# Upper-triangle loads in column chunks of 512, and the degree multiply moved to ScalarE

**Trace summary.** How to read it: one execution, slowest core, us unless ns; L and a number is a source line. 1 busy time by engine, 2 the same in 40 slices (tenths; PEclk the granted TensorE clock), 3 DMA queues, 4 the chain that set the end, 5 groups by cost and what they waited for, 6 DMA issues and landing times.

```text
span 178.2 us, 3109 instructions; the slowest of 8 cores (175.8 to 178.2 us)
## 1 busy us (share of the span) xinstructions
PE 152.7 (86%) x848; PEld 70.0 (39%) x848; DVE 104.7 (59%) x396; ACT 62.0 (35%) x206; POOL 17.8 (10%) x28
## 2 busy tenths in 40 slices
PE   0273887997997989999999999999999999999920
PEld 0251353553553443453333433333243436356610
DVE  3789978998779697376600471660058076007854
ACT  0675458897687948131200021100110120012100
POOL 2053111011105315400000000000000000000000
PEclk9997599999999999999999999999999999999985
DMA  4899999999999989999940000000000000000111
GB/s 70 262 335 323 326 322 336 313 339 314 307 324 316 269 88 343 311 343 333 310 149 1 0 0 4 0 0 0 0 0 0 4 2 0 0 4 2 49 40 29
DMA packets 12064, 27.46 MB, mean 154 GB/s; under 512 B 1808, under 2 KB 5136, under 8 KB 12048
## 3 DMA queue, kind: packets, MB, share of 16 engines
q1 hardware_dynamic: 12048, 27.27, 49.8%
HBM read 26.74 MB, written 0.52 MB: 153 GB/s over the span
## 4 chain that ended last, share of the span: by engine, by line
PE 57%; SPq 24%; DMA 10%; DVE 4%; issue 2%; ACT 1%; DVEq 0%; ACTq 0%
PE acc L426 43%; SPq L316 14%; SPq L314 10%; DMA k_upper<-upper 10%; PE gates L426 4%; PE turned L408 4%; PE acc L387 3%; PE turned L371 1%; DVE x_residual L698 1%; PE acc L390 1%; PE turned L406 1%; DVE k_upper L764 0%; DVE gates L681 0%; DVE k_upper L638 0%; DVE k_upper L734 0%
## 5 line engine op out<-in xcount | busy, mean ns | idle before, releaser
L426 PE MATMUL acc<-adjacency,k_upper 128*64 128x512 f32 (+1 forms) x384 | 77.1, 558 | 0.1
L426 PEld LDWEIGHTS acc<-adjacency,k_upper 128*64 128x64 f32 x384 | 27.0, 137 | 45.9 <-issue 43.3
L734 DVE SCALAR_TENSOR_TENSOR k_upper<-turned,k_upper 128x64 f32<-128x64 f32 x48 | 7.6, 220 | 43.3 <-PE turned L408 43.1
L491 ACT ACTIVATE gates<-gates 128x512 f32<-128x512 f32 (+3 forms) x40 | 20.4, 528 | 13.9 <-PE gates L360 13.9
L638 DVE SCALAR_TENSOR_TENSOR k_upper<-k_upper,gates 128x512 f32<-128x512 f32 (+3 forms) x40 | 23.5, 603 | 2.0 <-ACT gates L491 1.6
L628 DVE TENSOR_TENSOR k_upper<-k_upper,adjacency 128x512 f32<-128x512 f32 (+3 forms) x37 | 22.6, 627 | 3.0 <-DMA k_upper<-upper 2.9
L501 ACT ACTIVATE adjacency<-turned 128x256 f32<-128x256 f32 (+1 forms) x64 | 23.1, 383 | 1.4 <-PE turned L371 1.4
L390 PE MATMUL acc<-k_upper,degree_h 128*64 128x512 f32 (+3 forms) x80 | 22.2, 561 | 0.0
L371 PE MATMUL turned<-ident,k_upper 128*128 128x128 f32 x120 | 19.1, 284 | 1.9 <-ACT adjacency L501 1.0
L360 PE MATMUL gates<-u_right,u_left 128*128 128x512 bf16 (+3 forms) x40 | 13.8, 378 | 8.0 <-DVE k_upper L638 7.4
L509 ACT ACTIVATE product_out<-acc 128x512 f32<-128x512 f32 (+1 forms) x8 | 4.5, 566 | 45.3 <-PE acc L426 43.3
(11 more groups left out here) (69 smaller groups left out, 107.2 us busy)
## 6 DMA issues: line engine op xcount, KB each, us to landing
adjacency<-upper SPq DMA_DIRECT2D x10, 512.0 KB, 13.5
k_upper<-upper SPq DMA_DIRECT2D x10, 512.0 KB, 15.4
adjacency<-lower SPq DMA_DIRECT2D x8, 512.0 KB, 12.2
adjacency<-upper SPq DMA_DIRECT2D x2, 448.0 KB, 12.9
k_upper<-upper SPq DMA_DIRECT2D x2, 448.0 KB, 14.3
adjacency<-lower SPq DMA_DIRECT2D x2, 448.0 KB, 11.3
adjacency<-upper SPq DMA_DIRECT2D x2, 384.0 KB, 14.7
k_upper<-upper SPq DMA_DIRECT2D x2, 384.0 KB, 16.3
```

What stands on the lines that cost most here:

```text
L426: m = nc.tensor.matmul(acc_of(n)[a * C:(a + 1) * C, :], h[l][:, j * C:(j + 1) * C], Wt[:, j, c * CH + k0 * P:c * CH + k1 * P], start=(j == ...
L491: nc.scalar.activation(gates[:, u % GATES, 0:n], gates[:, u % GATES, 0:n], ACT.Sigmoid).then_inc(gated, 1)
```

**Starting point.**

| | us |
|---|---|
| median of 3 runs | 181.55 (180.41 to 182.18) |
| the profiled execution, its own time | 180.28 |
| its span on the slowest core (core 6) | 178.2 |
| spans of the other cores | 175.8 to 177.9 |
| PE busy | 152.7 (86%) |
| VectorE busy | 104.7 (59%) |
| ScalarE busy | 62.0 (35%) |
| DMA, mean over the span | 153 GB/s |

**Task.**

```python
# x: 8 x 2048 x 64, adj: 8 x 2048 x 2048, float32
h = relu(layernorm(x))
Ws = 0.5 * (adj + adj^T)
K = Ws * sigmoid(U @ U.T)              # U: 2048 x 16
d = rsqrt(max(K.sum(-1), 1e-12))
x = x + w_scale * ((K * d[:, None] * d[None, :]) @ h)
g = relu(layernorm(x))
for l in range(3):
    y = adj^T @ (g @ W[l]) + b[l] + g
    g = relu(layernorm(y) * gamma[l] + beta[l])
out = x + g
```

**Patch.** Before, a block row of the first eight came in two pieces (up to column 1024, and the rest), and one of the last eight in one. After it, each block row comes in pieces cut at columns 512, 1024, 1536 and 2048: 40 pieces for 24, each loaded twice as before and laid out piece by piece in HBM. Each unit waits for its own piece. The multiply of `degree_h` by the node scale, with its maximum with 0, goes from VectorE to ScalarE, as a Relu with a scale per partition. The small bound of the degree on VectorE is written as another instruction, and the orders of TensorE, VectorE and ScalarE are new.

```diff
 def upper_pieces(N):
     T = N // P
-    return [(m, lo, hi) for m in range(T) for lo, hi in
-            (((m * P, N // 2), (N // 2, N)) if m < T // 2 else ((m * P, N),))]
+    cuts = [[N // 2, N] if m < 0 else range(N // 4, N + 1, N // 4) for m in range(T)]
+    ends = [[hi for hi in cuts[m] if hi > m * P] for m in range(T)]
+    return [(m, lo, hi) for m in range(T) for lo, hi in zip([m * P] + ends[m], ends[m])]
...
-    TENSOR_ORDER = ("gggggtgggt01tgggttg01tgggtgt01gtttgtgtg01gttttgggt10ggt01gtgtgt10gtgtttgt10gtggt"
-                    "tgt010gtggt10tgtt000001l11111")
-    VECTOR_ORDER = ("vmammmasbmatmaammasbmatmaammasbmatmaammasbmtaamammsabmatmasbmatammasbmtaammsabam"
-                    "tmaamsmbasmbtataammmasbsmtabasmtmbsbatsbtmsbtt")
-    SCALAR_ORDER = ("qssssusessssesseeesessesseseeseseseseessesesseesesseeseesseeseesesseesseseeees")
+    TENSOR_ORDER = ("gggggtggt01ggttgtgttg10gtgtggtt10tgtggt10ggtgttggtt10ggtg01gtgt01gtgtttg10gtgtgt"
+                    "tgt101gtggt00gttt000001l11111")
+    VECTOR_ORDER = ("vmmammasbmamamaamsbammaammaasmmbamamsbaammaamasmmbaammsabmaamsbmamamsabmaammasma"
+                    "sbmbaamammsbsabammsabmsabmssbb")
+    SCALAR_ORDER = ("qssssssudeessseesdseesessesdeseesdseseessesedsseeedsssdeseessedesseeseedsdsseees"
+                    "dsedsesedeeddd")
...
-        w_in = [[sem(f"row_in_{m}_{q}") for q in range(2 if m < SPLIT_ROWS else 1)] for m in range(T)]
+        w_in = [[sem(f"row_in_{m}_{q}") for q in range(sum(row == m for row, _, _ in UPPER))] for m in range(T)]
...
-            return w_in[m][c // 2 if m < SPLIT_ROWS else 0]
+            return w_in[m][[lo <= first_tile(m, c) * P < hi for row, lo, hi in UPPER if row == m].index(True)]
...
+            def times_degree(n):            # on ScalarE
+                act.wait_ge(scale_made, n + 1)
+                mine = dh[:, n * C:(n + 1) * C]
+                nc.scalar.activation(mine, mine, ACT.Relu, scale=scale[:, n:n + 1]).then_inc(dh_made, 1)
...
-                nc.vector.scalar_tensor_tensor(out=deg_var[:, n:n + 1], in0=deg[:, n:n + 1], scalar=2.0 * DEG_EPS,
-                                               in1=x_var[:, n:n + 1], op0=ALU.max, op1=ALU.mult).then_inc(deg_made, 1)
+                nc.vector.tensor_scalar(deg_var[:, n:n + 1], deg[:, n:n + 1], 2.0 * DEG_EPS, x_var[:, n:n + 1],
+                                        ALU.max, ALU.mult).then_inc(deg_made, 1)
...
-            def times_degree(n):            # on VectorE
-                dve.wait_ge(scale_made, n + 1)
-                mine = dh[:, n * C:(n + 1) * C]
-                nc.vector.scalar_tensor_tensor(out=mine, in0=mine, scalar=0.0, in1=scale[:, n:n + 1].broadcast_to([P, C]),
-                                               op0=ALU.max, op1=ALU.mult).then_inc(dh_made, 1)
```

More of the change, by code:

```diff
@@ L65, in adjacency_mixer @@
     LAST = [UNITS.index((m, NC - 1)) for m in range(T)]
-    SPLIT_ROWS = HT
+    UPPER = upper_pieces(N)
     def first_tile(m, c):
@@ L304, in rows_of @@
                 return src[at:at + P * w].rearrange("(p w) -> p w", w=w)
-            UPPER = upper_pieces(N)
             LOWER = lower_pieces(N)
@@ L534, in _ @@
                     turn_to_sbuf(i)
+                elif kind == "d":
+                    times_degree(i)
                 elif kind == "q":
@@ L830, in _ @@
                     bound_degree(i)
-                elif kind == "t":
-                    times_degree(i)
                 else:
```

**Predicted.** The prediction took the loads to set the pace up to about 63 us, with the last landing and the layers unchanged; a backlog smaller by some 0.8 us gave 181.55 - 0.8 = 180.7 us, range 178.4 to 183.4.

**After the run.** New time over old: 1.0108, so slower.

The changed kernel takes 182.69 us (median of 15 runs, 182.20 to 183.95), the kernel before 180.88 us (median of 15, 180.14 to 182.65): the ratio is 1.0108, with a 95% interval of 1.0089 to 1.0127. A ratio is estimated from all of them and can differ by up to 0.2% from the quotient of the two medians. The profiled execution has a span of 181.4 us on its slowest core, core 7, beside 178.2 us.

A forecast was written before the change was run, and what follows sets the result against it.

The forecast's parts named there:

- the change moves no byte, so the last landing stays: Loading stretch: pieces halved, bytes the same, so the last upper piece still lands near 63 us.
- counter-case: Loading stretch: ScalarE waits in order for GpSimd's node scale, or smaller pieces load more slowly; 2 us lost give 183.6 us.
- the last upper piece: End of the loads: the chain of waits down SyncE's issues was said to end with its landing at 63.21 us.
- What finer pieces should return, earlier starts: Units of 512 columns wait for 256 KB twice, not 512 KB; small return, as VectorE's load waits were 2.9 us in all.
- the gain at the start: Kernel start: next to nothing, since VectorE reaches its first product at 13.56 us, after GpSimd added the first unit at 11.0.
- The price of the multiply on ScalarE: 16 degree multiplies at an estimated 0.25 us each: 4 us on ScalarE, some 3 of them in the loading stretch.
- ScalarE at over 90% of the loading stretch: Between 26 and 62 us: ScalarE, with 5.35 us left, takes some 3 us of multiplies and is then over 90% busy.
- The other part of the fear: ScalarE waits in order for GpSimd's node scale and holds back gates and evictions; part of the 2 us loss case.
- the prediction's hope that a freer VectorE would give time back: VectorE sheds 3.5 us of multiplies and 1.6 us of waits; with fewer load waits, the backlog shrinks some 0.8 us.
- The layers did not change: The three layers after the loads run on TensorE with no load in their way; expected to stay unchanged.
- The issues on SyncE: 80 issues for 48, at 0.4 to 0.7 us each: about 50 us, just inside the 60.

**Why the prediction was wrong.**

The forecast was 180.7 us, a gain of 0.8 us on the 181.55 us of three runs, too small to be told from nothing, with a chance of 0.22 for slower by over 1%. The kernel became 1.8 us slower, by medians 180.88 to 182.69 us, a ratio of 1.0108. The time lies inside the range of 178.4 to 183.4; the direction was missed.

**The main cause is the shorter packet.** Each load of an upper piece moves 128 packets, one for each partition and as long as its contiguous run: 4096 bytes for 1024 columns, 2048 for 512. Cutting the pieces at 512 columns makes 10240 packets of the upper triangle out of 6144, of the same bytes. At a DMA share of 0.98 to 1.01 in both kernels, the loading stretch runs at 297 to 304 GB/s where it ran at 315 to 319. With the finer pieces alone the kernel took 182.3 us for 179.78, a ratio of 1.0123. With nothing changed but the packets of the wide pieces, halved inside the same 48 loads, it took 182.96 us for 179.85, a ratio of 1.0153. With the pieces put back and the rest of the change kept it took 180.55 us for 179.78, a ratio of 1.0036. From the mean time and size of a packet in the two kernels, 131.8 ns for 2.65 KB and 84.8 ns for 1.63 KB, a packet costs 9.8 ns beside its bytes; 4096 more of them over 16 engines are 2.5 us, an estimate. The last landing, a median over eight cores of one execution, was measured 2.6 us later. That the two are so close is in part luck. The landing moved 1.7 us with the finer pieces alone, 1.35 us with the halved packets in 48 loads, and 3.95 us between old and new pieces under the new orders, and the landings on the cores of one execution spread over some 3 us. TensorE's clock is not the cause: its granted clock has a mean of 0.976 over the eight cores before and 0.979 after.

**The step that failed first: the change moves no byte, so the last landing stays.** The prediction priced the loads by their bytes and the issues by their number, and gave the packet no price. It named slower loading of smaller pieces only as one half of its counter-case. The window of 26 to 62 us in the kernel before already showed the queue full, at a share of 0.99, and whatever a packet costs by itself then comes on top. The runs showed a packet's own cost of 9.8 ns in place of nothing, and a last landing later by 2.6 us in place of an unchanged one.

The Trainium skill's page "DMA: Bandwidth & Descriptors" states in its specifications that 512 bytes are the least transfer for line rate. The packets here had a mean of 1.63 KB after the change and still lost 5% of the rate, so the measurement decides against reading that figure as "no cost above it". The same page of the Trainium skill, under "Why small descriptors are slow (HBM only)", tells of a fixed overhead of about 3 cycles for each packet and of descriptor data that come with each operation. The fixed term of 9.8 ns agrees with it in kind, and is larger: 3 cycles at the 850 MHz of that page of the Trainium skill are 3.5 ns, an estimate.

**A row was read wrongly.** The prediction called the load in the chain of waits, landed at 63 us, the last upper piece. It was issued at 46.16 us, and pieces went on being issued until 53.6 us; the last landed at 65.5 us on that core. The chain names the load that released the waiting instruction, not the last one of the stage. The end of the stage moved with the last landing: by the medians over the eight cores, the last contraction with the lower blocks starts 13.1 us after it in the kernel before and 13.35 us after it in the changed one. That distance is not given by the loads alone, as it was 18 us with the multiply moved to ScalarE and nothing else changed.

**What finer pieces should return, earlier starts, did not show.** VectorE waited for loads a median of 1.8 us before and 3.2 us after: the later landings outweighed that each unit needs a smaller piece, if that gave anything. With the finer pieces alone it waited 4.2 us. Finer pieces with finer waits, at 1.0123, and half-length packets in the old pieces with the old waits, at 1.0153, have intervals that overlap widely. If the finer wait is worth something, it is less than these runs can tell. The prediction put the gain at the start at next to nothing, and no run shows one.

**The price of the multiply on ScalarE was too low.** Taken as 0.25 us each, it measured 0.352 us in the mean, and ScalarE waited 8.4 us for GpSimd's node scale in its order. The page "ScalarE: Activation LUTs" of the Trainium skill gives, under "Rules for kernel authors", about 0.3 us for an ACTIVATE whose bias is a pointer (here the scale is one) and 0.83 ns for each element, which for 64 elements makes 0.35 us, an estimate; the trace agrees with it, 0.350 us in the median. The prediction also feared ScalarE at over 90% of the loading stretch; with the multiply in it, it was busy 29.87 of the 36 us from 26 to 62 us, less than the 30.65 of before. The other part of the fear, that it waits in order and holds back gates and evictions, is real. With the multiply moved to ScalarE and nothing else changed the kernel took 185.49 us, a ratio of 1.031: VectorE then waited 6.8 us for sigmoids and 6.1 us for evictions, up from 1.6 and 0.5. The new orders of the change remove most of it: with the coarse pieces, the same multiply in them cost 0.36%. So the prediction's hope that a freer VectorE would give time back failed too: those 0.36% are on the side of loss.

**What held.** The layers did not change: their first long stretch takes 17.32 us in both, and starts 3.1 us later in the profiled executions. The issues on SyncE, 80 for 48, did not become the limit: with packets halved, two loads for each copy of a wide piece took 183.08 us and single ones 182.96.

The single costs, 1.23% for the pieces and 0.36% for the rest, make more than the 1.08% of the whole; at the lower ends of their intervals they make 0.91%, so the difference can be noise. Of the 0.36%, the multiply, the orders and the rewritten bound of the degree were not told apart: the multiply left on VectorE under the new orders was not tried.

**What to carry to other kernels.**

Where the loads bound a stage and the DMA share is at 1, look at the length of the contiguous run that each packet carries before cutting pieces: here cutting 4 KB runs to 2 KB cost 5% of the rate, and more DMAs with the same packets cost nothing that could be told. Ask of a finer piece what wait it would end, and compare that with the fixed cost of its packets; some 2 us of waits could not pay for 4096 more packets, 2.5 us by the estimate above. A small task moved to another engine is priced with its wait in that engine's order, and the orders are then made anew: from 185.49 us in the old orders to 180.55 us in the new ones, that was worth 2.7% here.

**What the runs showed of the hardware that was not expected.**

- A packet's fixed cost can be read from the queue rows of two kernels: 131.8 ns for 2.65 KB and 84.8 ns for 1.63 KB give 9.8 ns for each and 46 ns for each 1000 bytes. The single packets of the kernel before alone give 9.6 and 46.2 ns.
- Loads over 64 partitions make a queue slow. With the wide pieces loaded as two halves of the partitions at full width, the stretch from 26 to 62 us ran at 225 to 253 GB/s and the kernel took 196.8 us, a ratio of 1.0945. On core 3, the slowest, the queue between 26 and 52 us was:

```profile
q1 hardware_dynamic: 2284, 5.85, 104.1%
```

  That is 189.6 ns for a packet of 2.56 KB, where the line of the 128-partition DMAs gives 127.6 ns. The share of busy time is over 1 and the rate a fifth to over a quarter lower. The loads that were left whole slowed too: a packet of 2048 bytes, of a piece that was not split, took 142.5 ns in the mean over the eight cores, for 96.6 ns before. Why is not settled here.
- The DMA share did not tell the rate once it was near 1: 0.99 stood beside 316 GB/s and beside 299 GB/s.
